# Queries and keys projected already transposed, head norms summed on TensorE and spread by DMA

## The edit

The projection of a pair now takes the weights as the stationary side, so that queries and keys come out with the head's columns on the partitions and the tokens along the free side; no transpose follows. ScalarE copies the three tiles of a pair to `raw` and squares them; TensorE sums the squares over the partitions with the ones-tiles `mark`, once for two pairs, with 12 rows of sums for each of 4 groups of tokens; VectorE takes the inverse roots (of one 128x128 tile); the rows go to DRAM, and six broadcasting DMAs a pair bring them to `scale`, with which VectorE multiplies `raw` (and with the gains). Scores read `raw`. The layer norm's factor is applied to the tokens ahead of the projection. Projections are now made one batch ahead, one pair in each slot. The denominators stand behind the last score group of the slot. The residual has two buffers. The last pair's denominators are spread by matmuls and two copies and no DMA. SyncE's issues and the two banks have a new order.

```diff
@@ SyncE @@
+            def store_norms(m, group):
+                chain = 2 * m + group
+                wait(sp, rn_chain, RN_STEPS * (chain + 1))
+                for i in range(2):
+                    wait(sp, scale_done[i], 96 * chain)
+                for t in range(T):
+                    sp.dma_start(rn_rows[:, t, :], rn[t * TILE_C:t * TILE_C + RN_ROWS, :]).then_inc(rn_stored, 16)
+
+            def spread_norms(m, i):
+                n = PAIRS * m + i
+                wait(sp, rn_stored, 64 * (n // 2 + 1))
+                wait(sp, norm_done, 3 * (n - 1))
+                for k in range(3):
+                    for h in range(2):
+                        r = 6 * (i % 2) + 2 * k + h
+                        sp.dma_start(scale[i % 2][h * DH:(h + 1) * DH, k, :],
+                                     rn_of[r:r + 1, :].broadcast_to([DH, N])).then_inc(scale_done[i % 2], 16)
...
             def iteration(b, par, post, late, prep, ahead):
+                if post:
+                    load_residual(b - 1)
                 if b <= B - 4:
                     load_tokens(b + 3, 1 - par)
+                store_norms(b, 1)
+                spread_norms(b, 2)
                 if post:
                     spread_den(b - 1, PAIRS - 1)
+                spread_norms(b, 3)
                 spread_den(b, 0)
+                if prep:
+                    store_norms(b + 1, 0)
+                    spread_norms(b + 1, 0)
+                spread_den(b, 1)
+                if prep:
+                    spread_norms(b + 1, 1)
                 if late:
                     store(b - 2)
-                if post:
-                    load_residual(b - 1)
-                for i in range(1, PAIRS - 1):
-                    spread_den(b, i)
+                spread_den(b, 2)
@@ TensorE @@
+            def project(m, i):
...
+                for k in range(3):
+                    use = ("pj", m, i, k)
+                    wait(pe, *vacant(*use))
+                    pe.matmul(bank_of(*use)[:], w_c[:, (3 * i + k) * P:(3 * i + k + 1) * P], xT[:], start=True,
+                              stop=True).then_inc(written(*use)[0], 1)
...
+            def sum_squares(m, group):
+                use = ("ssq", m, group)
+                wait(pe, sq_done, PAIRS * m + 2 * group + 2)
                 wait(pe, *vacant(*use))
...
+                for i in range(2):
+                    for k in range(3):
+                        for t in range(T):
+                            mm = pe.matmul(bank_of(*use)[t * TILE_C:(t + 1) * TILE_C, 0:P], mark[:, 3 * i + k, :],
+                                           sq[i][:, k, t * P:(t + 1) * P], start=(i == 0 and k == 0),
+                                           stop=(i == 1 and k == 2))
                 mm.then_inc(written(*use)[0], 1)
...
-            def transposes(m, i, par, parts=range(3)):
-
-                if m == 0:
-                    wait(pe, norm_done, i + 1)
-                elif i == 0:
-                    wait(pe, norm_done, T * (m + 1))
-                for k in parts:
-                    use = pair_use(m, i, k)
-                    wait(pe, *vacant(*use))
-                    for t in range(T):
-                        mm = pe.transpose(bank_of(*use)[:, t * P:(t + 1) * P],
-                                          qk[par][:, t, (3 * i + k) * P:(3 * i + k + 1) * P], ident[:])
-                    mm.then_inc(written(*use)[0], 1)
...
                     scores(b, i, 0, 2)
                     scores(b, i, 1, 0)
...
+                    if prep:
+                        project(nb, i)
+                    scores(b, i, 1, 1)
+                    scores(b, i, 1, 2)
+                    if i >= 1:
+                        denominators(b, i - 1)
+                    elif post:
+                        denominators(p, PAIRS - 1)
+                    if i >= 1:
+                        values(b, G * i - 1)
+                    elif post:
+                        values(p, UN - 1)
...
-                    if i >= 1:
-                        denominators(b, i - 1)
-                    elif post:
-                        denominators(p, PAIRS - 1)
-                    scores(b, i, 1, 1)
-                    scores(b, i, 1, 2)
@@ ScalarE @@
+            def p_copy(m, i):
+                n = PAIRS * m + i
+                wait(act, s_done, UNITS * G * (n - RAW_BUFS + 1))
+                for k in range(3):
+                    wait(act, *written("pj", m, i, k))
+                    act.copy(raw[n % RAW_BUFS][:, k, :], bank_of("pj", m, i, k)[:]).then_inc(copied("pj", m, i, k)[0], 1)
...
@@ VectorE @@
+            def normalize(m, i):
+                n = PAIRS * m + i
+                kq, by = raw[n % RAW_BUFS], scale[i % 2]
+                wait(ve, scale_done[i % 2], 96 * (n // 2 + 1))
+                ve.tensor_tensor(kq[:, 0, :], kq[:, 0, :], by[:, 0, :], ALU.mult).then_inc(norm_done, 1)
+                for g in range(G):
+                    ve.scalar_tensor_tensor(out=kq[:, 1 + g, :], in0=kq[:, 1 + g, :],
+                                            scalar=gain[:, g * PAIRS + i:g * PAIRS + i + 1], in1=by[:, 1 + g, :],
+                                            op0=ALU.mult, op1=ALU.mult).then_inc(norm_done, 1)
...
+                        inverse_norms(b, 1)
...
+                        if prep:
+                            inverse_norms(nb, 0)
...
+                    if i < 3:
+                        normalize(b, i + 1)
                     elif prep:
...
+                        normalize(nb, 0)
                     if i >= 1:
                         invert(b, i - 1)
                     elif post:
                         invert(p, PAIRS - 1)
```

More of the change, by code:

```diff
@@ L37 @@
 P_BUFS, S_BUFS = 4, 3
-V_BUFS = [3, 3, 3, 2]
+V_BUFS, RAW_BUFS = 2, 5
 TILE_C = 32
 LAST_WARM = 12
-RN_STEPS = 13
-PAIR_HEADS = HEADS // PAIRS
-PAIR_W = PAIR_HEADS * DH
+RN_STEPS, RN_ROWS = 12, 12
+PAIR_W = 3 * P
 WARM = 20
[L47 to L68, removed]
@@ L71, with bank_sequence @@
[L71 to L79, removed]
+def bank_sequence():
+    uses = [("xT", 0)]
+    for i in range(PAIRS):
+        uses += [("pj", 0, i, k) for k in range(3)] + [("ssq", 0, 0)] * (i == 1)
+    uses += [("v", 0, t) for t in range(T)] + [("ssq", 0, 1), ("xT", 1)]
+    for b in range(B):
+        nb, prep = b + 1, b <= B - 2
+        for i in range(PAIRS):
+            uses += [("pj", nb, i, k) for k in range(3)] * prep
+            if i == 0:
+                uses += [("den", b - 1, PAIRS - 1)] * (b >= 1) + [("v", nb, 0), ("v", nb, 1)] * prep
+                uses += [("mix", b)] * (b >= 1)
+            elif i == 1:
+                uses += [("den", b, 0)] + [("ssq", nb, 0)] * prep + [("op", b)] * (b >= 1)
+            elif i == 2:
+                uses += [("den", b, 1)] + [("v", nb, 2), ("v", nb, 3)] * prep
+            else:
+                uses += [("den", b, 2)] + [("ssq", nb, 1)] * prep + [("x1T", b)] + [("xT", b + 2)] * (b <= B - 3)
+    return uses + [("mix", B), ("den", B - 1, PAIRS - 1)] + [("last_x1T", half) for half in range(2)]
@@ L80, in bank_use @@
+BANK_AT = {use: n for n, use in enumerate(bank_sequence())}
+def bank_use(use):
+    n = BANK_AT[use]
     return n % 2, n // 2
@@ L117, in build @@
         xT = sb("xT", [P, T * P])
[L118 to L129, removed]
+        raw = [sb(f"raw{i}", [P, 3, N]) for i in range(RAW_BUFS)]
+        sq = [sb(f"sq{i}", [P, 3, N]) for i in range(2)]
+        scale = [sb(f"scale{i}", [P, 3, N]) for i in range(2)]
+        ssg = sb("ssg", [P, P]); ssh = sb("ssh", [P, P])
+        ysq = sb("ysq", [P, P]); yxx = sb("yxx", [P, P])
+        bits = sb("bits", [P, P], INT32)
+        rn = sb("rn", [P, P])
+        vs = [[sb(f"vs{t}_{i}", [P, KW]) for i in range(V_BUFS)] for t in range(T)]
         prob = [sb(f"prob{i}", [P, P_LEN]) for i in range(P_BUFS)]
@@ L142, in build @@
         y = res
-        xres = sb("xres", [P, T, D])
+        xres = [sb(f"xres{i}", [P, T, D]) for i in range(2)]
         x1 = xres
@@ L273, in spread_den @@
                 n = PAIRS * b + i
-                wait(sp, *copied(*den_use(b, i)))
+                wait(sp, *copied("den", b, i))
                 for g in range(G):
@@ L313, in _, with token_transpose @@
             wr, wi = wf[:, 0, :], wf[:, 1, :]
-            def token_transpose(m, par):
-                use = token_use(m)
+            def token_transpose(m):
                 wait(pe, x_centered, T * (m + 1))
-                wait(pe, *vacant(*use))
-                for t in range(T):
-                    mm = pe.transpose(bank_of(*use)[:, t * P:(t + 1) * P], xin[par][:, t, :], ident[:])
-                mm.then_inc(written(*use)[0], 1)
[L323 to L329, removed]
-                    wait(pe, *vacant(*use))
-                    pe.matmul(bank_of(*use)[:], xT[:, t * P:(t + 1) * P], w_c[:, c * 512:(c + 1) * 512],
-                              start=True, stop=True).then_inc(written(*use)[0], 1)
@@ L334, in first_project @@
```

(176 more changed lines are left out.)

538 lines of the change are left out of this document (180 added, 358 removed).

## What the kernel has to compute

```
x = _rmsnorm(tokens, norm_w)
q = (x @ Wq) ... ; kv = x @ Wkv ...
q = _mh_rmsnorm(q, q_gamma)      # q / ||q|| per token and head, times a gain per head and column
k = _mh_rmsnorm(k, k_gamma)
sim = tanh((q k^T) / SOFTCLAMP) * SOFTCLAMP * DH ** -0.5, causal mask
attn = softmax(sim); out = attn v
```

## Baseline

| what | value |
|---|---|
| time, median of 3 | 663.63 us (660.73 to 665.39) |
| the profiled execution: time, span | 663.39 us, 661.1 us |
| TensorE matmul busy | 585.7 us, 89% |
| ScalarE busy | 496.5 us, 75% |
| VectorE busy | 463.1 us, 70% |
| GpSimd busy | 225.3 us, 34% |
| bytes moved on the DMA queue of the kernel | 26.83 MB, 14.6% of 16 engines' span |
| mean granted clock of TensorE | 0.978 |
| the chain that ended last | TensorE 45%, ScalarE 18%, VectorE 14%, GpSimd 9%, DMA 8% |

### Profiler output for the unedited kernel

One profiled execution on the slowest core, in us unless ns is written; L12 is line 12 of the kernel. 1 busy time (PEld: TensorE's weight loads), 2 busy tenths in 40 slices (PEclk: granted clock), 3 DMA queues, 4 the chain that ended last, 5 costly groups with the idle time before them and its releaser, 6 DMA issues.

```text
span 661.1 us, 11261 instructions
## 1 busy us (share of the span) xinstructions
PE 585.7 (89%) x4199; PEld 327.4 (50%) x4199; DVE 463.1 (70%) x981; ACT 496.5 (75%) x606; POOL 225.3 (34%) x384
## 2 busy tenths in 40 slices
PE   8986979799998999999999999999898988898864
PEld 6443434355454644455454654555454644565544
DVE  4967484667768678777768678777757687446655
ACT  4985867868887879878887878888887876768700
POOL 2351121224431644225332644135432335223413
PEclk9998989999999999999999999999999988899997
DMA  4000011011111110212121110012111011112220
GB/s 147 1 16 12 26 36 53 1 37 52 37 53 37 39 50 23 48 37 69 37 53 37 28 53 30 33 37 69 37 37 32 20 59 39 33 37 69 58 72 23
DMA packets 29567, 27.53 MB, mean 42 GB/s; under 512 B 3265, under 2 KB 20938, under 8 KB 29514
## 3 DMA queue, kind: packets, MB, share of 16 engines
q1 hardware_dynamic: 29514, 26.83, 14.6%
HBM read 22.62 MB, written 4.19 MB: 41 GB/s over the span
## 4 chain that ended last, share of the span: by engine, by line
PE 45%; ACT 18%; DVE 14%; POOL 9%; DMA 8%; issue 4%; SPq 2%; POOLq 0%; DVEq 0%; ACTq 0%
PE score L384 11%; PE acc L402 10%; PE bank L331 10%; POOL prob L886 6%; ACT prob L715 6%; DMA spread<-den_rows 6%; ACT prob L708 5%; PE bank L423 4%; PE bank L433 4%; DMA den_rows<-rden 2%; PE bank L366 2%; DVE ssq L1001 2%; SPq L282 2%; POOL xin L874 2%; DVE p_sum L1064 2%
## 5 line engine op out<-in xcount | busy, mean ns | idle before, releaser
L886 POOL TENSOR_SCALAR_AFFINE_SELECT prob<-prob 128x256 f32<-128x256 f32 x256 | 153.7, 633 | 378.6 <-ACT prob L715 378.6
L708 ACT ACTIVATE prob<-score 128x768 f32<-128x768 f32 (+1 forms) x192 | 160.2, 881 | 33.7 <-PE score L384 32.6
L384 PE MATMUL score<-qT,kT 64*128 64x512 f32 (+3 forms) x1024 | 167.5, 457 | 0.0
L402 PE MATMUL acc<-prob,vs 128*64 128x512 f32 (+3 forms) x1024 | 153.9, 443 | 11.7 <-DVE og L1081 11.7
L715 ACT ACTIVATE prob<-prob 128x1792 f32<-128x1792 f32 (+1 forms) x128 | 155.5, 1269 | 0.0
L331 PE MATMUL bank<-w_c,xT 128*128 128x512 f32 x224 | 111.0, 620 | 8.6 <-ACT qk L649 7.9
L402 PEld LDWEIGHTS acc<-prob,vs 128*64 128x64 f32 x1024 | 68.4, 138 | 100.7 <-issue 68.8
L384 PEld LDWEIGHTS score<-qT,kT 64*128 64x128 f32 x1024 | 87.9, 190 | 53.0 <-issue 37.1
L1061 DVE TENSOR_TENSOR p_sum<-prob 128x768 f32<-128x768 f32 x64 | 69.4, 1085 | 46.5 <-POOL prob L886 45.9
L1081 DVE TENSOR_TENSOR og<-acc,spread 128x512 f32<-128x512 f32 x64 | 43.3, 688 | 54.3 <-DMA spread<-den_rows 54.0
L649 ACT COPY qk<-bank 128x512 f32<-128x512 f32 x84 | 48.7, 590 | 35.8 <-PE bank L331 35.7
(11 more groups left out here) (119 smaller groups left out, 500.5 us busy)
## 6 DMA issues: line engine op xcount, KB each, us to landing
spread<-den_rows SPq DMA_DIRECT2D x128, 128.0 KB, 3.2
xin<-in_L_attn_tokens_dram SPq DMA_DIRECT2D x8, 256.0 KB, 3.5
den_rows<-rden SPq DMA_DIRECT2D x32, 64.0 KB, 1.5
xres<-in_L_attn_tokens_dram SPq DMA_DIRECT2D x8, 256.0 KB, 3.6
out_dram<-res SPq DMA_DIRECT2D x7, 256.0 KB, 3.0
prob<-in_L_attn_Wkv_dram SPq DMA_DIRECT2D x2, 256.0 KB, 4.1
prob<-in_L_attn_Wq_dram SPq DMA_DIRECT2D x1, 384.0 KB, 4.7
w_out<-in_L_attn_Wout_dram SPq DMA_DIRECT2D x1, 256.0 KB
```

What stands on the lines that cost most here:

```text
L384: mm = pe.matmul(s[:, h, at:at + N - j * P], kT[i % 2][rows, j * P:(j + 1) * P], qT[i % 2][rows, g, j * P:N], start=True, stop=True)
L402: mm = pe.matmul(acc[h * DH:(h + 1) * DH, g, j * P:N], vs[j][b % V_BUFS[j]][:, head * DH:(head + 1) * DH], prob[q % P_BUFS][:, P_AT[j][h]: ...
L708: act.activation(prob[q % P_BUFS][:, at:at + 2 * w].rearrange("p (g n) -> p g n", g=2), score[(UNITS * k + u) % 2][:, :, 0:w], ACT.Tanh).t ...
L886: gp.affine_select(out=blk, in_=blk, compare_op=ALU.is_ge, fill=0.0, base=0, pattern=[[0, 2], [1, P]], channel_multiplier=-1).then_inc(mas ...
```

## On the chip

The edit cost 2.2% of the run time.

The changed kernel took 678.26 us (median of 4, 676.17 to 680.45); the kernel before, run beside it, 662.49 us (median of 4). The ratio is 1.022, with a 95% interval of 1.017 to 1.027: 2.2% slower. The profiled execution took 678.67 us with a span of 676.9 us, against a span of 661.1 us before.

A forecast was written before the change was run, and what follows sets the result against it. The prediction took TensorE to bound the kernel in the middle. It summed 663.6 - 33 + 10 - 4 + 17, less some 8 us in the first batch, to about 645 us, range 618 to 674.

The forecast's parts named there:

- TensorE's own work: On TensorE, 384 transposes of 57.4 us go and sums of squares of 24 us come: about 33 us less.
- The start and the end: First scores 10 us later, some 8 us back in the first batch, about 4 us back at the last pair's spread.
- The late denominators and the broadcasts: Most slots: `acc` waits up to 1 us; twice a batch, broadcasts delay the spread 1 to 3 us; together 17 us.
- opposite case: Broadcasts hold up each slot's denominators' spread by 2 to 3 us; about 690 us; slower by over 1% 0.23.

## Afterwards

### Why the prediction was wrong

The forecast was 645 us and 2.8% faster; the kernel took 678.3 us, 2.2% slower.

**The main cause.** The change took work from TensorE, which bounded the kernel, and so made a loop through DMA the new bound: denominators, inversion, store to DRAM, spread (four broadcasts back), weighing (VectorE scales the product with the values by them, which frees its buffer), value product, scores, projection, scores, next denominators. Before, in the middle of the kernel, a slot (one of the four parts of a batch) took 18.0 to 20.2 us with TensorE busy 75.25 of 80 us, and in three of four the loop had slack. The change shortened that work and at once made the loop, and what hangs on it, longer at three places. Putting the denominators back ahead of the last two score groups brought the kernel from 678.3 to 653.4 us. Leaving out five of six broadcasts of the norms brought it to 660.3, and giving the token transposes another PSUM bank to 664.6. All three together brought it to 616.9 us, 61.4 us less, with TensorE busy 77.97 of 80 us again. That run did not normalize all heads, so it is a measure of the cost and no kernel to use.

The early denominators alone turn the loss into a gain over the kernel before, but not in the middle: there a batch still took 76.1 us, against 74.9 before and 79.2 in the changed kernel. Only with all three undone was the middle clearly shorter than before, at 69.8 us a batch.

**TensorE's own work.** The forecast was 33 us less, from 57.4 us of transposes gone and 24 us of sums of squares added. The sums took 25.5 us; this step held, and with all three places undone, at a granted clock of 0.985, TensorE's matmul busy time was 555.8 us, 29.9 less than before. But in the changed kernel it fell only from 585.7 to 580.7 us, mostly because the clock fell: the granted clock was 0.938 and had been 0.978, and the score and value matmuls, the same in number, took 8.2 and 10.6 us longer (167.5 to 175.7, 153.9 to 164.5). This was not foreseen. In the 3.8 us behind each of the six long waits for a bank the granted clock was 0.50, once 0.57.

**The start and the end.** The forecast gave 10 us more at the start, 8 back in the first batch, and 4 back at the end. First scores came 14.3 us later (36.81 us, before 22.46), but the fifth denominators came 9.1 us earlier, and the end, with the last pair spread by matmuls, gave 5.5 us. These terms were too cautious, and no cause of the miss.

**The late denominators and the broadcasts: the step that failed.** They were priced at 17 us together, as up to 1 us in most slots and 1 to 3 us twice a batch, each added to a kernel still bound by TensorE. Undone one at a time they gave back 24.8 and 17.9 us, 42.7 in sum. Part of the gap is arithmetic: 1 to 3 us twice in each of eight batches is 16 to 48 us by itself, so 17 was the bottom of the forecast's own prices, taken without a reason. And the new order of the queue puts six broadcasts ahead of each of the four spreads of a batch, not of two.

The other part is the mechanism. The forecast kept TensorE as the bound, and that was the mistake. Once the loop binds, every microsecond on it counts in the slot, on the DMA side and on the way back over TensorE alike. In the changed kernel a slot with a free queue took 16.5 us: 7.3 from denominators to weighing and 9.2 back. In the slots with six broadcasts just ahead, the first part took 9.3 to 9.4 us in three of the four middle batches, since the store was issued late and landed in about 2.4 us in place of 1.55. With the denominators early, the way back took as little as 7.7. TensorE waited for the weighing not by up to 1 us but by up to 4.9 us, 13 times and 32.4 us in all. The forecast's opposite case, that the broadcasts hold up the spread by 2 to 3 us in every slot and the time is 690, named the right chain and came nearer to the time; the hold-up was about 2 us in one slot of four.

The Trainium skill, in "DMA: Bandwidth & Descriptors", section "Rules for kernel authors", advises to issue a DMA early, compute, and wait on its semaphore late. This trace agrees: the work that stood between the denominators and the weighing was what hid some 8 us of inversion and DMA (8.3 us in one slot before), the change removed some of it and moved the issue later, and moving the issue back gave 24.8 us.

**The bank order: a term that was missing.** Small work on TensorE goes through two PSUM banks in turn. The new sums of squares were put two uses ahead of the token transposes, in the same bank, and VectorE empties that bank only behind the weighings, which wait for the denominators' DMA. That cost TensorE 37.2 us of waiting in six batches, and the slot that holds this wait took 24.8 us in place of 18.3. Undoing it alone gave back only 13.7 us, because the wait had covered the same late chain: the wait for the weighing rose from 32.4 to 53.5 us. With the denominators early as well the two gave 34.0 us.

**Is the late place bad in itself?** No. The kernel before, with only its denominators moved to the late place, took 656.7 us, ratio 0.991 (0.988 to 0.995): its wait for the row sums fell by 18.2 us, its wait for the weighing rose by 11.2, and its loop had slack in three slots of four.

### What to carry to other kernels

When a change takes work from the engine that bounds a kernel, look for the loop that this work was hiding: add up one turn, DMA issue, landing, weighing and the way back, and compare it with the work that is left in a slot. If the loop is longer, the order of one queue, the place of one matmul group and the choice of one buffer each cost in every turn that it touches. What a wait measures is not what undoing it gives back, since the next one takes over: 37.2 us of waiting for a bank gave 13.7 us. And what one place gives back depends on the others: leaving out the broadcasts gave 17.9 us alone, and 27.4 us once the other two places were undone. Ask of every shared buffer which engine empties it and what that engine waits for ahead of it in its own program order.

### What the runs showed of the hardware

The clock cost nearly as much as the waits. With the denominators put back ahead of the last two score groups, TensorE waited 12.6 us less in its three largest waits, and its busy time, for the same matmuls, fell by 11.3 us. In the changed kernel, TensorE did nothing in a wait of 5.7 us for the bank, and the granted clock was 0.57 in the 3.8 us behind it (that is mostly 1.2 of 2.4 GHz); eight score matmuls took 2.89 us in place of 1.77. From 352 to 358 us, with TensorE busy all along, it was 1.00 again. A shorter wait did it too: after 3.04 us without work, 16 value matmuls took 4.06 us in place of 2.38, at a granted clock of 0.58. The Trainium skill, in "TensorE: Matmul & The Clock Gate", section "What's actually happening", says that the throttled state is the default and activity releases it; the trace agrees, with 0.57 behind the wait and 1.00 in the busy stretch that followed.

A small store slows down behind broadcasts: 64 KB to DRAM landed in 1.55 us on a free queue, and in 2.36 us right behind six broadcasts of 128 KB, which themselves took the issuing queue 3.65 us. With one broadcast in place of six it landed in 1.53 to 1.55 us in the same slots of the middle batches.
